# Token-order gathers in the last stage of a macaron network kernel

## The chip, the cores and the metric

The kernel runs on one core of a Trainium2 chip. The metric is device time in microseconds of one execution, as the median of several runs.

## The reference

A batch of 4 sequences of 1024 tokens, 128 features each (4096 tokens), passes through six residual stages, each with a layer norm ahead: ffn0 (a shared and a top-1 expert network), a mixture of state-space experts (mamba), ffn0 again, ffn1, attention, ffn1 again. The part that matters is ffn1:

```python
logits = x @ Wg + bg
topk_scores, topk_idx = top_k(logits, 2)
topk_scores = softmax(topk_scores)
h = tokens @ W1[e] + b1[e]
a = gelu(h) if e % 2 == 0 else silu(h)
y = a @ W2[e] + b2[e]
out = sum over the two experts of score * y
x = x + 0.5 * out
```

There are 8 experts, 128 x 512 and 512 x 128. Each token uses two of them.

## The kernel before

The activations `x` stay in on-chip memory as 32 tiles of 128 tokens, 8 groups (`NG`) of 4 tiles (`GRP`). The stages run in the order of `STAGES` (line 15). Each is made of blocks; the engines meet between two blocks, and `Bench.start` (line 84) puts a short block ahead of a block that uses new counters (semaphores), in which SP primes those that have a lead.

An ffn1 stage (`ffn1`, line 2081) normalises and scores the tokens (`prepare`), routes them (`route`, line 387) and runs `experts` (line 777). Routing sorts the 8192 token-expert pairs by expert into 71 slots (`SLOTS2`) of 128 pairs. It leaves `k.slot_token`, the token of each slot row; `k.slot_row`, the row of `y_rows` in device memory where a pair's output belongs in token order; and `k.pos`, the slot position of each pair, by choice and token tile. `k.gate` holds the score with its factor of 0.5.

In `experts` GpSimd (POOL) gathers a slot's 128 normalised rows by an indirect DMA (line 816), at most 8 slots ahead of TensorE's transpose (line 845). TensorE multiplies by W1 (line 857), VectorE adds the bias (line 937), ScalarE applies gelu or tanh (lines 903, 906), VectorE completes silu for odd experts (line 947), TensorE multiplies by W2 (line 869), and VectorE writes the output with its bias into a ring of four buffers `k.y` (line 960) once the store of four slots earlier has landed.

There are two ways to store. With `by_token` off, POOL scatters the slot's 128 rows to their places in token order by an indirect DMA (`scatter`, line 822), in turn with its gathers and 8 slots behind them. With `by_token` on, SP writes the slot as it stands, one direct DMA of 64 KB (line 838), and POOL only gathers. In both, POOL waits for all stores at the end. The first ffn1, which has attention behind it, runs with `by_token` on; the second, which has only the output stage behind it, with it off.

Who reads `y_rows` follows from that. `attend` (line 994) fetches the rows by `k.pos`: 64 indirect DMAs of 128 rows on POOL (`fetch`, line 1085), and VectorE adds them with their gates (line 1120). The final stage `store` (line 2016) takes them in token order: SP issues 16 direct loads of 256 KB (`bring_back`, line 279, DMA at 286), one for each group and choice; VectorE adds a group once its two loads are in (`take_back`, line 289, operation at 306, 8 to a group); SP stores the group to the output (line 2036).

Of the kernel before, what the change touches and what calls it, by code (L numbers as in the profile page):

```python
# [9 lines left out]
ALU = mybir.AluOpType  # L10
# [4 lines left out]
STAGES = ("ffn0", "mamba", "ffn0", "ffn1", "attn", "ffn1")  # L15

P = 128
D = 128
BATCH, SEQ = 4, 1024
TOK = BATCH * SEQ  # L20
NT = TOK // P
GRP = 4
NG = NT // GRP
# [72 lines left out]
def bcast(ap, axis, n):  # L96

    shape = list(ap.shape)
    return ap.unsqueeze(axis).to_broadcast(shape[:axis] + [n] + shape[axis:])
# [41 lines left out]
def prepare(k, router, nr, loads, keep_rows):  # L141

    with ExitStack() as stack:
        back = k.scope(stack)("back", [P, NG, k.pending, GRP, D]) if k.pending else None
        normalised(k, back, router, nr, loads, keep_rows)
# [128 lines left out]
def back_counters(k):  # L274
    k.first_added, k.added = k.counter("back_first_added"), k.counter("back_added")
    return [k.counter(f"back_returned{g}", 16) for g in range(NG)]


def bring_back(k, sp, top, back, returned):

    if not top:
        return
    kept = k.y_rows[0:TOK * top, :].rearrange("(p c t) d -> p c t d", p=P, c=top)
    for g in range(NG):
        for c in range(top):
            sp.dma_start(back[:, g, c], kept[:, c, g * GRP:(g + 1) * GRP, :]).then_inc(returned[g].sem, 16)  # L286


def take_back(k, dve, g, top, back, returned):


    if not top:
        return
    V = k.nc.vector
    dve.wait_ge(returned[g].sem, returned[g].at(top))  # L295
    if top == 1:
        xg = k.x[:, g * GRP * D:(g + 1) * GRP * D]
        V.scalar_tensor_tensor(xg, back[:, g, 0].rearrange("p j d -> p (j d)"), 0.5, xg,
                               ALU.mult, ALU.add).then_inc(k.added.sem, 1)
        dve.wait_ge(k.added.sem, k.added.at(g + 1))  # L300
        return
    for c in range(top):
        for j in range(GRP):
            t = g * GRP + j
            xt = k.x[:, t * D:(t + 1) * D]
            ins = V.scalar_tensor_tensor(xt, back[:, g, c, j, :], k.gate[:, c, t:t + 1], xt, ALU.mult, ALU.add)  # L306
        if c == 0:
            ins.then_inc(k.first_added.sem, 1)
            dve.wait_ge(k.first_added.sem, k.first_added.at(g + 1))
    ins.then_inc(k.added.sem, 1)  # L310
    dve.wait_ge(k.added.sem, k.added.at(g + 1))
# [1704 lines left out]
def store(k, S, out):  # L2016

    nc = k.nc
    top = k.pending
    returned = back_counters(k)  # L2020
    back = S("back", [P, NG, top, GRP, D])
    out_stored = k.counter("output_stored", 16)
    by_group = out.rearrange("b t d -> (b t) d").rearrange("(g j p) d -> p g j d", p=P, j=GRP)
    k.start()
    with nc.Block() as block:
        @block.vector
        def _(dve):
            for g in range(NG):
                take_back(k, dve, g, top, back, returned)

        @block.sync
        def _(sp):
            bring_back(k, sp, top, back, returned)
            for g in range(NG):
                sp.wait_ge(k.added.sem, k.added.at(g + 1))
                sp.dma_start(by_group[:, g], k.x[:, g * GRP * D:(g + 1) * GRP * D].rearrange("p (j d) -> p j d", j=GRP)
                             ).then_inc(out_stored.sem, 16)
            sp.wait_ge(out_stored.sem, out_stored.at(NG))
# [4 lines left out]
SLOTS2 = (2 * TOK + NE * (P - 1)) // P  # L2043


def macaron(nc, w, out):
    with ExitStack() as ctx:
        k = Bench(nc, ctx)
        setup(k, w)
        for i, stage in enumerate(STAGES):  # L2050
            if stage == "ffn1":
                ffn1(k, w, by_token=STAGES[i + 1:i + 2] == ("attn",))
            else:
                {"ffn0": ffn0, "attn": attend, "mamba": mamba}[stage](k, w)
        with ExitStack() as stack:
            store(k, k.scope(stack), out)

# [20 lines left out]
        experts(k, 1, SLOTS1, EARLY)  # L2078


def ffn1(k, w, by_token):

    nc = k.nc
    done = k.counter("router_biased")
    with ExitStack() as stack:
        S = k.scope(stack)
        k.w1, k.w2 = S("w1", [P, NE, FF]), S("w2", [P, NE, FB, D])
        k.b1, k.b2 = S("b1", [P, NE * FB]), S("b2", [P, NE * D])
        k.rows_in, k.gT, k.w_slot = S("rows_in", [P, 8, D]), S("gT", [P, 2, P]), S("w_slot", [P, 2, FF])
        k.inner_slot, k.hb, k.y = S("inner_slot", [P, 4, FF]), S("hb", [P, 4, FF]), S("y", [P, 4, D])  # L2090
        loads = [
            (k.w1[:, :, :], w["L1_ffn_W1"].rearrange("e d f -> d e f")),
            (k.b2[:, :], w["L1_ffn_b2"].rearrange("e d -> (e d)").unsqueeze(0).to_broadcast([P, NE * D])),
            (k.w2[:, :].rearrange("p e b d -> p (e b) d"), w["L1_ffn_W2"].rearrange("e (b p) d -> p (e b) d", p=P)),
            (k.b1[:, :], w["L1_ffn_b1"].rearrange("e (b p) -> p (e b)", p=P)),
        ]
        prepare(k, k.wg1[:, :], NE, loads, True)
        k.start()
        with nc.Block() as block:
            @block.vector  # L2100
            def _(dve):
                l3 = k.logits[:, 0:NT * NE].rearrange("p (t e) -> p t e", e=NE)
                nc.vector.tensor_tensor(l3, l3, bcast(k.bg[:, :], 1, NT), ALU.add).then_inc(done.sem, 1)
                for e in range(1, NE, 2):

                    nc.vector.tensor_scalar(k.w2[:, e], k.w2[:, e], 0.5, None, ALU.mult).then_inc(done.sem, 1)
                dve.wait_ge(done.sem, done.at(1 + NE // 2))
        done.close(1 + NE // 2)
        route(k, SLOTS2)
        experts(k, 2, SLOTS2, by_token=by_token)  # L2110


# [23 lines left out]
```

## Time and profile before

| | us |
|---|---|
| median of 3 runs | 2007.29 |
| lowest and highest | 2006.67, 2008.32 |
| the profiled execution's own time | 2008.26 |
| its span, first to last instruction | 2006.5 |
| PE (TensorE) busy | 1629.9 |
| DVE (VectorE) busy | 1364.4 |
| POOL (GpSimd) busy | 1063.1 |
| ACT (ScalarE) busy | 844.5 |

Busy times are sums over the whole span. A stage has its own limit, so they are read by stretch. In the rows, L960 is line 960 of the kernel; "out<-in" names what an operation writes and reads; "idle before", in brackets in a timeline, is time in which the engine did nothing ahead of the operation, with what ended it. "issue" is time in which the engine waited for nothing that the profile shows. PEld is TensorE's weight load. POOLq and SPq are the sequencers of those engines, which issue DMAs.

### The profile page before, as it was taken

What the parts mean: (1) busy time and instruction counts of PE and PEld (TensorE: products, weight loads), DVE (VectorE), ACT (ScalarE), POOL (GpSimd) and SP (SyncE); (2) the same over time, 40 slices, a digit from 0 to 9 for tenths busy, and PEclk for the clock granted to TensorE, in tenths of its full rate; (3) what the DMA queues carried; (4) which work ended last, traced back from release to release, by engine and by line L of the source; (5) the groups of instructions that cost most, each with busy time, mean ns of one, the idle gap of its engine ahead of it and who ended that gap; (6) DMA issues with size and microseconds to landing.
All of it is one profiled execution on the core that took longest, in us unless ns stands there. A gap on an engine that the chain in (4) does not pass through costs nothing. (4 is left out here: it accounts for less than half of the span.)

```text
span 2006.5 us, 37162 instructions
## 1 busy us (share of the span) xinstructions
PE 1629.9 (81%) x10974; PEld 1362.9 (68%) x11039; DVE 1364.4 (68%) x3042; ACT 844.5 (42%) x1874; POOL 1063.1 (53%) x1172
## 2 busy tenths in 40 slices
PE   6889943699999999999988889844997388559882
PEld 4569941488888888888875569843987166548772
DVE  4535457699999999999955545476465366664545
ACT  2213223455555555555532223213664265145541
POOL 2136624477777777677751136526441661167772
PEclk9989956799999999999997999956999589569997
DMA  7001130000000000000005001150211110401114
GB/s 226 1 23 40 41 86 0 0 1 1 1 1 1 1 1 1 1 1 1 1 1 184 1 26 42 37 179 23 63 59 44 43 36 8 137 18 51 48 50 146
DMA packets 68555, 81.59 MB, mean 41 GB/s; under 512 B 25488, under 2 KB 40752, under 8 KB 68416
## 3 DMA queue, kind: packets, MB, share of 16 engines
q1 hardware_dynamic: 54432, 51.46, 8.2%
q0 software_dynamic: 13856, 28.40, 5.0%
q8 instruction: 70, 1.15, 0.2%
q14 instruction: 69, 0.57, 0.1%
q10 hardware_dynamic: 128, 0.02, 0.0%
HBM read 54.93 MB, written 24.90 MB: 40 GB/s over the span
## 5 line engine op out<-in xcount | busy, mean ns | idle before, releaser
L816 POOL DMA_INDIRECT rows_in<-xn_rows,slot_token x188 | 198.1, 1054 | 116.7 <-PE ps L845 64.7
L1684 DVE SCALAR_TENSOR_TENSOR cv<-ps,cw,cv 128x1021 f32<-128x1021 f32 (+2 forms) x192 | 245.0, 1276 | 13.0 <-ACT cv L1586 10.5
L869 PE MATMUL ps<-w,inner_slot 128*128 x1760 | 238.9, 279 | 10.6 <-DVE y L960 7.6
L857 PE MATMUL ps<-gT,w_slot 128*128 128x128 f32 x1760 | 244.6, 283 | 2.2 <-ACT gT L891 2.0
L869 PEld LDWEIGHTS ps<-w,inner_slot 128*128 128x128 f32 x1760 | 213.6, 192 | 21.1 <-issue 18.8
L857 PEld LDWEIGHTS ps<-gT,w_slot 128*128 128x128 f32 x1760 | 219.4, 196 | 12.4 <-issue 3.7
L822 POOL DMA_INDIRECT y_rows<-y,slot_row x149 | 145.8, 978 | 115.3 <-DVE y L954 88.9
L1864 POOL TENSOR_TENSOR y<-t,sz 128x256 f32<-128x256 f32 x128 | 94.4, 737 | 187.1 <-DVE t L1728 184.2
L937 DVE TENSOR_TENSOR hb<-ps,b 128x512 f32<-128x512 f32 x142 | 98.2, 692 | 136.0 <-PE ps L857 135.8
L1464 PE MATMUL ps<-xnT,win 128*128 128x512 f32 x256 | 131.6, 639 | 21.1 <-DVE cv L1684 17.8
L1513 PE MATMUL ps<-XB,LM 128*128 128x64 f32 x1024 | 142.5, 262 | 0.0
L495 POOL TENSOR_TENSOR oh_slot<-match,tile_of 128x284 bf16<-128x284 bf16 (+1 forms) x48 | 46.5, 969 | 172.8 <-DVE match L476 172.8
L1513 PEld LDWEIGHTS ps<-XB,LM 128*128 128x128 f32 x1024 | 134.9, 192 | 0.0
L1842 POOL TENSOR_TENSOR xbc<-th,cv 128x1024 f32<-128x1024 f32 x44 | 103.8, 2358 | 44.1 <-DVE th L1689 43.9
L927 DVE COPY w_slot<-w 128x1024 f32 x78 | 54.0, 694 | 107.2 <-PE ps L861 97.5
L1592 ACT ACTIVATE th<-cv 128x1024 f32<-128x1024 f32 x64 | 67.6, 1057 | 131.7 <-POOL xbc L1842 85.4
L1708 DVE SCALAR_TENSOR_TENSOR LM<-LM,past 128x512 f32<-128x512 f32 x128 | 102.4, 800 | 17.9 <-ACT LM L1606 5.3
L1849 POOL TENSOR_TENSOR Xw<-XB,wst 128x256 f32<-128x256 f32 x128 | 106.0, 828 | 5.9 <-DVE sz L1693 4.2
L845 PE MATMUL ps<-ident,rows_in 128*128 128x128 f32 x220 | 64.4, 295 | 44.7 <-DMA rows_in<-xn_rows,slot_token 34.0
L1597 ACT ACTIVATE sz<-ps 128x256 f32<-128x256 f32 x128 | 48.5, 379 | 124.1 <-PE ps L1473 124.1
L753 ACT ACTIVATE gl<-ps 128x512 f32<-128x512 f32 x64 | 38.2, 597 | 147.6 <-PE ps L707 147.6
L896 ACT ACTIVATE gl<-ps 128x512 f32<-128x512 f32 x78 | 46.6, 598 | 124.2 <-PE ps L861 124.2
(284 smaller groups left out, 4197.3 us busy)
## 6 DMA issues: line engine op xcount, KB each, us to landing
w<-in_L_ffn_W SPq DMA_DIRECT2D x6, 2048.0 KB, 10.8
xn_rows<-xn SPq DMA_DIRECT2D x32, 256.0 KB, 3.7
back<-y_rows SPq DMA_DIRECT2D x32, 256.0 KB, 5.2
y_rows<-y SPq DMA_DIRECT2D x71, 64.0 KB, 1.5
rows_in<-xn_rows,slot_token POOLq DMA_INDIRECT x220, 2.7
y_rows<-y,slot_row POOLq DMA_INDIRECT x149, 2.3
out_x<-x SPq DMA_DIRECT2D x8, 256.0 KB, 3.5
win<-in_L_attn_in_w SPq DMA_DIRECT2D x1, 1544.0 KB, 9.4
```

Source lines behind the costliest of these rows:

```text
L816: nc.gpsimd.indirect_dma_start(k.rows_in[:, q, :], None, k.xn_rows[:, :], bass.IndirectOffsetOnAxis(ap=k.slot_token[:, s:s + 1], axis=0)). ...
L822: nc.gpsimd.indirect_dma_start(kept, bass.IndirectOffsetOnAxis(ap=k.slot_row[:, s:s + 1], axis=0), k.y[:, s % RING, :], None).then_inc(sto ...
L857: ins = nc.tensor.matmul(h1[:, u, b * P:(b + 1) * P], w[:, b * P:(b + 1) * P], k.gT[:, r, :], start=True, stop=True)
L869: ins = nc.tensor.matmul(py[:, q % 2, :], k.inner_slot[:, q % RING, b * P:(b + 1) * P], w_dn[:, ds(e * (FB * D) + b * D, D)], start=(b == ...
L937: V.tensor_tensor(k.hb[:, q, :].rearrange("p (b t) -> p b t", b=FB), h1[:, q, :].rearrange("p (b t) -> p b t", b=FB), bcast(k.b1[:, ds(e * ...
L1464: ins = nc.tensor.matmul(piece[:, half * 512:(half + 1) * 512], m.win[:, e, ZW + blk * P:ZW + (blk + 1) * P], k.xnT[:, seq * SEQ + half * ...
L1513: ins = nc.tensor.matmul(bankY[:, hd], M[:, r, h * P:(h + 1) * P], XB[:, r, hd], start=False, stop=True, skip_group_check=True)
L1684: inc(V.scalar_tensor_tensor(out, piece[:, 0:SEQ - back], m.cw[:, c, i:i + 1], out, ALU.mult, ALU.add), tap_done if i < 2 else a["conv"])
L1708: inc(V.scalar_tensor_tensor(heads(M[:, r, :]), heads(L[:, r, :]), LARGE, bcast(past[:, :], 1, MH), ALU.min, ALU.mult), b["M"])
L1842: inc(G.tensor_tensor(channels(pas, blk), th[:, :], cv[:, n % 2, :], ALU.mult), a["silu"])
L1849: inc(G.tensor_tensor(heads(Xw[:, r, :]), heads(XB[:, r, 0:ZW]), bcast(m.wst[:, c:c + MH], 2, HD), ALU.mult), b["Xw"])
L1864: inc(G.tensor_tensor(y2[:, u % 8, :], t2[:, u % 2, :], sz[:, u % 8, :], ALU.mult), b["y2"])
```

## The change

The second ffn1 runs with `by_token` on as well. The final stage then no longer loads `y_rows` in order by SP: POOL issues 64 indirect fetches by `k.pos`, for each group 4 tiles of the first choice and 4 of the second. VectorE waits for all 8 of a group, adds the four of the first choice and then the four of the second, and SP stores the group as before. Eight counters, one for each group, are new and have no lead.

```diff
--- before.py
+++ after.py
@@ -2017,20 +2017,38 @@
 
     nc = k.nc
     top = k.pending
-    returned = back_counters(k)
+    back_counters(k)
+    fetched = [k.counter(f"last_fetched{g}", 16, lead=0) for g in range(NG)]
     back = S("back", [P, NG, top, GRP, D])
     out_stored = k.counter("output_stored", 16)
     by_group = out.rearrange("b t d -> (b t) d").rearrange("(g j p) d -> p g j d", p=P, j=GRP)
     k.start()
     with nc.Block() as block:
+        @block.gpsimd
+        def _(pool):
+            for g in range(NG):
+                for c in range(top):
+                    for t in range(g * GRP, (g + 1) * GRP):
+                        nc.gpsimd.indirect_dma_start(back[:, g, c, t % GRP, :], None, k.y_rows[0:SLOTS2 * P, :],
+                                                     bass.IndirectOffsetOnAxis(ap=k.pos[:, c * NT + t:c * NT + t + 1], axis=0)
+                                                     ).then_inc(fetched[g].sem, 16)
+
         @block.vector
         def _(dve):
+            V = nc.vector
             for g in range(NG):
-                take_back(k, dve, g, top, back, returned)
+                dve.wait_ge(fetched[g].sem, fetched[g].at(top * GRP))
+                for c in range(top):
+                    if c:
+                        dve.wait_ge(k.first_added.sem, k.first_added.at(g + 1))
+                    for j in range(GRP):
+                        t = g * GRP + j
+                        xt = k.x[:, t * D:(t + 1) * D]
+                        ins = V.scalar_tensor_tensor(xt, back[:, g, c, j, :], k.gate[:, c, t:t + 1], xt, ALU.mult, ALU.add)
+                    ins.then_inc((k.added if c else k.first_added).sem, 1)
 
         @block.sync
         def _(sp):
-            bring_back(k, sp, top, back, returned)
             for g in range(NG):
                 sp.wait_ge(k.added.sem, k.added.at(g + 1))
                 sp.dma_start(by_group[:, g], k.x[:, g * GRP * D:(g + 1) * GRP * D].rearrange("p (j d) -> p j d", j=GRP)
@@ -2047,11 +2065,8 @@
     with ExitStack() as ctx:
         k = Bench(nc, ctx)
         setup(k, w)
-        for i, stage in enumerate(STAGES):
-            if stage == "ffn1":
-                ffn1(k, w, by_token=STAGES[i + 1:i + 2] == ("attn",))
-            else:
-                {"ffn0": ffn0, "attn": attend, "mamba": mamba}[stage](k, w)
+        for stage in STAGES:
+            {"ffn0": ffn0, "ffn1": ffn1, "attn": attend, "mamba": mamba}[stage](k, w)
         with ExitStack() as stack:
             store(k, k.scope(stack), out)
 
@@ -2078,7 +2093,7 @@
         experts(k, 1, SLOTS1, EARLY)
 
 
-def ffn1(k, w, by_token):
+def ffn1(k, w):
 
     nc = k.nc
     done = k.counter("router_biased")
@@ -2107,7 +2122,7 @@
                 dve.wait_ge(done.sem, done.at(1 + NE // 2))
         done.close(1 + NE // 2)
         route(k, SLOTS2)
-        experts(k, 2, SLOTS2, by_token=by_token)
+        experts(k, 2, SLOTS2, by_token=True)
 
 
 # ---- launch: one core; inputs and outputs as the reference has them ----
```

## Rows read from the trace of the kernel before

**Rows 1.** The page's first line: span of the profiled execution.

```profile
span 2006.5 us, 37162 instructions
```

**Rows 2.** Windows: us; PE, PEld, DVE, ACT, POOL busy; clock; DMA share.

```profile
1399.00:1547.00 148.00, 139.52 (x1148) 131.40 (x1147) 86.94 (x175) 88.23 (x199) 59.19 (x61) 1.00 0.21 58
1799.00:1974.00 175.00, 154.77 (x1151) 135.11 (x1149) 87.04 (x174) 88.74 (x200) 133.34 (x132) 1.00 0.17 49
```

**Rows 3.** Groups of POOL, first run: busy us, mean ns, idle before.

```profile
L816 POOL DMA_INDIRECT rows_in<-xn_rows,slot_token x71 | 69.5, 979 | 75.2 <-PE ps L845 63.8 <-POOLq L87 6.5 <-issue 4.9
```

**Rows 4.** Groups of POOL, second run of the expert stage.

```profile
L816 POOL DMA_INDIRECT rows_in<-xn_rows,slot_token x71 | 73.0, 1028 | 27.5 <-issue 20.4 <-SPq L809 6.2 <-PE ps L845 0.9
L822 POOL DMA_INDIRECT y_rows<-y,slot_row x71 | 70.0, 986 | 25.1 <-issue 17.7 <-DVE y L960 7.4
```

**Rows 5.** Waits of the second run: total us, times, longest.

```profile
PEld ps L845 <- DMA rows_in<-xn_rows,slot_token: 19.6, 37, 1.3
```

**Rows 6.** Line 960, outputs, both runs: ns min/median/max, first and last start.

```profile
L960 DVE TENSOR_TENSOR y<-ps,b x71: 282/291/293, 1399.1 to 1546.7; 128x128 f32<-128x128 f32 x71
...
L960 DVE TENSOR_TENSOR y<-ps,b x71: 282/291/293, 1799.1 to 1973.1; 128x128 f32<-128x128 f32 x71
```

**Rows 7.** Timeline of the end: start, us, engine, line, operation, idle before.

```profile
1973.08 0.29 DVE L960 TENSOR_TENSOR y<-ps,b 128x128 f32<-128x128 f32 x1 [1.03 <-PE ps L869]
1974.32 0.97 POOL L822 DMA_INDIRECT y_rows<-y,slot_row  x1 [0.30 <-issue]
1981.04 8.53 SPq L286 DMA_DIRECT2D back<-y_rows  x16
1984.35 2.31 DVE L306 SCALAR_TENSOR_TENSOR x<-back,gate,x 128x128 f32<-128x128 f32 x8 [10.98 <-DMA back<-y_rows]
1987.40 16.41 DVE L306 SCALAR_TENSOR_TENSOR x<-back,gate,x 128x128 f32<-128x128 f32 x56 [0.74 <-DMA back<-y_rows]
```

**Rows 8.** DMA issues on the page: the store by slot, us to landing.

```profile
y_rows<-y SPq DMA_DIRECT2D x71, 64.0 KB, 1.5
```

**Rows 9.** Line 947, the odd slots' operation, both runs.

```profile
L947 DVE SCALAR_TENSOR_TENSOR inner_slot<-inner_slot,hb x37: 681/682/694, 1421.9 to 1544.2; 128x512 f32<-128x512 f32 x37
...
L947 DVE SCALAR_TENSOR_TENSOR inner_slot<-inner_slot,hb x36: 681/682/750, 1822.2 to 1970.6; 128x512 f32<-128x512 f32 x36
```

**Rows 10.** Line 822, the last four scatters.

```profile
DMA to landing us min/median/max: 2.2/2.2/2.2
```

**Rows 11.** Timeline behind the first run: the attention stage begins.

```profile
1556.09 0.10 POOL L1089 MEMSET bqk<- 128x2 f32 x1 [32.32 <-POOLq L87]
...
1556.75 0.96 POOL L1085 DMA_INDIRECT back<-y_rows,pos  x1 [0.56 <-issue]
...
1565.51 0.94 POOL L1085 DMA_INDIRECT back<-y_rows,pos  x1 [0.30 <-issue]
...
1568.02 1.14 DVE L1120 SCALAR_TENSOR_TENSOR x<-back,gate,x 128x128 f32<-128x128 f32 x4 [7.54 <-DMA back<-y_rows,pos]
```

**Rows 12.** Timeline, from routing to the second run of the experts.

```profile
1784.52 0.23 DVE L520 TENSOR_TENSOR slot_row<-erow,rt 128x71 uint32<-128x71 f32 x1
1785.25 1.28 ACT L918 ACT_TABLE_LOAD   x1 [6.06 <-PEq L403]
1785.90 1.08 POOL L816 DMA_INDIRECT rows_in<-xn_rows,slot_token  x1 [6.17 <-SPq L809]
```

**Rows 13.** Line 1085, fetches of the attention stage, and their landing.

```profile
L1085 POOL DMA_INDIRECT back<-y_rows,pos x64: 940/944/1082, 1556.8 to 1658.9; - x64
...
DMA to landing us min/median/max: 2.4/2.5/3.3
```

**Rows 14.** Line 2036, stores of the output.

```profile
DMA to landing us min/median/max: 2.3/3.5/6.8
```

**Rows 15.** Timeline, attention stage: a fetch beside adds.

```profile
1592.95 2.33 DVE L1120 SCALAR_TENSOR_TENSOR x<-back,gate,x 128x128 f32<-128x128 f32 x8
...
1594.16 0.94 POOL L1085 DMA_INDIRECT back<-y_rows,pos  x1 [0.30 <-issue]
```

## The prediction

> **What bounds the kernel now.** I read the windows of the two runs of the top-2 expert stage first, because the kernel before holds both forms of it: the first run stores its outputs slot by slot, the second scatters them. The execution's span is 2006.5 us [rows 1]. Over the 70 slots from the first output to the last, GpSimd (POOL) is busy 59 of 148 us in the first run and 133 of 175 us in the second, at the same full TensorE clock of 1.00 [rows 2]. The reader is to see that the same slots take longer where POOL also scatters.
>
> Next the groups of POOL. In the first run it has 71 gathers and idles 63.8 us until TensorE has used up a row buffer: it is ahead [rows 3]. In the second it has 71 gathers and 71 scatters of about 1 us each, and its idle time is nearly all "issue", 0.30 us behind each; the wait for TensorE is down to 0.9 us [rows 4]. The table of waits has the other end: TensorE's weight load now waits 19.6 us for gathered rows [rows 5]. So POOL paces the second run: 175.0 us over 132 of its instructions is 1.33 us each, two to a slot, with some slack at the end, where only scatters are left. In outputs written by VectorE: 1399.1 to 1546.7 against 1799.1 to 1973.1 [rows 6], that is 147.6 against 174.0 us, 2.11 against 2.49 us a slot.
>
> The end follows from the timeline. Last output copy over at 1973.37, last scatter issued at 1974.32, first load of the last stage at 1981.04, adds from 1984.35 to 2003.81 [rows 7], each group's store behind its adds. Sixteen direct loads are issued in 8.53 us and the adds, once they run, have no gap, so VectorE bounds that stage. From the last output copy to the end: 2006.5 - 1973.37 = 33.1 us.
>
> **The change, part by part.**
> *Removed scatters, added stores.* 71 scatters leave POOL; 71 direct stores on SP replace them, each 1.5 us to landing [rows 8], shorter than the 2.11 us of a slot, and SP has no other work there. VectorE's wait for a stored buffer is four slots back, so the store is hidden; without that cover it would add at most 1.5 us a slot. POOL then has gathers alone and runs ahead, as in the first run. What is late next is the round of TensorE, VectorE and ScalarE. I take the first run's pace: 174.0 - 147.6 = **-26.4 us**. The slots differ in kind by one: 37 odd-expert slots in the first run, 36 in the second, and an odd slot has one more VectorE operation, of 0.68 us [rows 9]; so I put the ends at -25.7 and -27.1.
>
> *Last output to first fetch.* Before, the last scatter was issued at 1974.32 and lands 2.2 us after [rows 10], at 1976.5; the next stage's first transfer starts at 1981.04 [rows 7]. The wait, the end of one block, the short block that primes new counters and the start of the next are 4.5 us. The new stage primes the same one counter (its eight new ones start at zero). The same boundary behind the first run took from 1547.0 + 1.5 = 1548.5 to 1556.09 [rows 8, 11], 7.6 us, with sixteen counters to prime. The shortest block boundary near is 1784.75 to 1785.25, 0.5 us, and two of them make 1.0 [rows 12]. I take 4.5 (the same boundary), ends 1.0 and 7.6. POOL's first indirect transfer started 0.65 us behind ScalarE's first instruction there, 1785.90 against 1785.25 [rows 12]: +0.65, ends 0 and 0.65. With the store's landing, 1.5, the first fetch starts 6.7 us after the last output.
>
> *The fetches.* The sixteen direct loads leave; 8 groups x 2 choices x 4 tiles = 64 indirect fetches of 128 rows come, all on POOL, one behind the other, with nothing beside them. This is on the path in full. The attention stage makes the same 64: 940 ns at least, 944 in the median [rows 13], with 0.30 us of issue ahead of it [rows 15]. Eight in a row start from 1556.75 to 1565.51: 8.76/7 = 1.25 us each [rows 11]. 63 x 1.25 = **78.8 us** from the first start to the last. Ends: 0.94 + 0.30 = 1.24 (78.1) and POOL's 1.33 of the second run (83.8).
>
> *Behind the last fetch.* Landing 2.5 us after its start (rows 13; the group fetched up to 1565.51 was added from 1568.02, rows 11), at most 3.3. Then eight adds, 2.3 us, as the first eight of [rows 7]; the other 56 lie beside the fetches, since a group is fetched in 8 x 1.25 = 10.0 us and added in 2.3. They cost nothing while the fetches are the slower. Then the last store: before, 2006.5 - 2003.81 = 2.7 us from the last add to the end, with a best landing of 2.3 [rows 14]; ends 2.3 and 2.7.
>
> *Sum.* From the last output to the end: 6.7 + 78.8 + 2.5 + 2.3 + 2.7 = 93.0 us, against 33.1: +59.9. With the 26.4 saved: **+33.5 us**. Span 2040.0. The profiled execution took 2008.26 us, 1.76 over its span, and the median of the runs is 2007.29; I add the difference to the median: 2040.8 us. All low ends together give 5.9 less, all high ends 3.1 + 5.0 + 0.8 + 0.7 = 9.6 more: 2035 to 2050.
>
> **Two rules weighed.** The fetch at 1594.16 took 0.94 us, with 0.30 before it, while VectorE was in the middle of eight of the same adds, 1592.95 to 1595.28 [rows 15]. So the adds don't hold POOL up, and the sum has nothing for it. The Trainium skill, SBUF — State Buffer, "Who interferes with whom", says that a VectorE instruction with two SBUF inputs contends with a GpSimd instruction that reads SBUF, the later one waiting. These adds have two SBUF inputs and a fetch reads its indices from SBUF; by that rule rival 2 would hold, and row 15 doesn't show it.
> Every one of the 64 fetches occupied POOL at least 0.94 us for 64 KB [rows 13]. The Trainium skill, DMA: Bandwidth & Descriptors, "Anatomy of one DMA — SWDGE (gpsimd) path", calls descriptor generation small and says that many descriptors can be emitted before the cost shows; that is rival 3.
>
> **Rivals.**
> 1. *The second run keeps its pace.* Something other than POOL's two transfers a slot makes it 2.49 us. Then nothing is saved: +59.9, 2067 us. For it: TensorE is busy 154.8 us in the second run and 139.5 in the first. Against it: the counts of TensorE, VectorE and ScalarE agree to three instructions, and only POOL's is doubled, 132 against 61 [rows 2]; a matmul that is issued late shows as longer. 0.03.
> 2. *Adds hold the fetches up.* Seven groups' adds lie beside fetches; if POOL stood still for each, 7 x 2.3 = 16.1 us more: 2057 us. Against it row 15. 0.04.
> 3. *The other side: fetches flow at the rate of the data.* If POOL only handed fetches on, the stage would be bound by VectorE as before, and the end would come at 2006.5 - 26.4 - 1.0 = 1979 in span (the 1.0 is 7.7 us from last output to first load, now 6.7), 1980 us in the median. It decides at a pitch of 1.25 - 33.5/63 = 0.72 us a fetch; below it the kernel gains. 64 fetches at 0.94 or more, and as many gathers in the expert stage, speak against it. 0.02.
> That the stores don't do what they say is no rival: the first run does them in the same trace.
>
> **How the numbers follow.** The forecast has 0.90, the rivals 0.03, 0.04 and 0.02, and 0.01 is left. The range is the forecast's own bounds, 2035 to 2050, which leaves out the rivals' 0.09. A measurement of this kernel can tell 0.2%, 4 us, from no change. Faster only by rival 3: 0.02; within 0.2%, the rest: 0.01; slower, the forecast and rivals 1 and 2: 0.97.
>
> **What would show each step.** Right: 71 stores on SP in the second run, first to last output in about 148 us, POOL idle there for TensorE; 64 fetches in the last stage 1.25 us apart, VectorE waiting for them in every group, some 7 us at a time, and the chain that ended last made of POOL and its issue. Wrong: outputs still 2.49 us apart (rival 1); fetches longer than 0.94, or gaps over 0.30, where adds run (rival 2); a pitch near 0.7 (rival 3); or more than 7.6 us between the last store's landing and the first fetch.

## The result, and the profile after

The changed kernel takes 2044.37 us in the median of 8 runs (2042.89 to 2046.05), the kernel before 2006.98 us beside it (2005.84 to 2009.19). The ratio is 1.0187, 95% interval 1.0176 to 1.0198: slower by 37.4 us. The forecast was 2040.8 us, within 2035 to 2050. The profiled execution took 2048.41 us, with a span of 2046.7.

The page of the changed kernel, its first line and the chain that ended last. Before, that chain began at SP's loads; now it is a row of fetches.

```profile
span 2046.7 us, 37202 instructions
...
POOL 3%; issue 1%; DMA 0%; DVE 0%; POOLq 0%; DVEq 0%; PEldq 0%
POOL back L2032 3%; DMA back<-y_rows,pos 0%; DVE x L2047 0%; POOLq L2026 0%; DVEq L2026 0%; PEldq L2026 0%
```

First the gain. The windows of the second run, from its first to its last output (columns as in rows 2):

```profile
1802.00:1951.00 149.00, 140.82 (x1152) 132.06 (x1150) 86.47 (x174) 88.76 (x200) 60.07 (x61) 1.00 0.21 59
```

Its outputs (line 960), and its one group of POOL:

```profile
L960 DVE TENSOR_TENSOR y<-ps,b x71: 283/291/293, 1802.2 to 1950.8; 128x128 f32<-128x128 f32 x71
```

```profile
L816 POOL DMA_INDIRECT rows_in<-xn_rows,slot_token x71 | 69.9, 985 | 75.0 <-PE ps L845 64.3 <-POOLq L403 6.2 <-issue 4.6
```

The outputs take 148.6 us where they took 174.0 [rows 6], and POOL idles 64.3 us for TensorE: the row is almost that of the first run before [rows 3]. TensorE is busy 140.8 us with 1152 instructions, where 1151 took 154.8 before [rows 2].

Then the loss. The last stage's fetches and adds in the groups of that stretch (1950 to 2047):

```profile
L2032 POOL DMA_INDIRECT back<-y_rows,pos x64 | 60.9, 952 | 51.3 <-PEq L2026 32.1 <-issue 19.2
L2047 DVE SCALAR_TENSOR_TENSOR x<-back,gate,x 128x128 f32<-128x128 f32 x64 | 18.5, 350 | 74.4 <-DMA back<-y_rows,pos 74.1
```

The reader is to see VectorE's 74.1 us of waiting for fetched rows beside 18.5 us of work, and POOL's 64 x (0.95 + 0.30) us, with no idle time of another kind between them. POOL's other idle time, 32.1 us, lies ahead of the first fetch: the rest of the expert stage and the boundary.

The two ends of the stage, from the timeline:

```profile
1950.77 0.29 DVE L960 TENSOR_TENSOR y<-ps,b 128x128 f32<-128x128 f32 x1 [1.03 <-PE ps L869]
1960.03 0.95 POOL L2032 DMA_INDIRECT back<-y_rows,pos  x1 [32.13 <-PEq L2026]
1961.28 0.95 POOL L2032 DMA_INDIRECT back<-y_rows,pos  x1 [0.30 <-issue]
```

```profile
2039.20 0.94 POOL L2032 DMA_INDIRECT back<-y_rows,pos  x1 [0.30 <-issue]
2041.64 2.31 DVE L2047 SCALAR_TENSOR_TENSOR x<-back,gate,x 128x128 f32<-128x128 f32 x8 [7.59 <-DMA back<-y_rows,pos]
2043.98 0.37 SPq L2054 DMA_DIRECT2D out_x<-x  x1
```

The last output copy ended at 1951.06. Term by term against the prediction's sum, in us:

| | forecast | measured | off by |
|---|---|---|---|
| first to last output, less 174.0 | -26.4 | 148.6 - 174.0 = -25.4 | +1.0 |
| last output to first fetch | 6.7 | 1960.03 - 1951.06 = 9.0 | +2.3 |
| first to last fetch | 78.8 | 2039.2 - 1960.0 = 79.2 | +0.4 |
| last fetch to the adds | 2.5 | 2041.64 - 2039.20 = 2.4 | -0.1 |
| eight adds | 2.3 | 2.3 | 0 |
| last add to the end | 2.7 | 2046.67 - 2043.95 = 2.7 | 0 |
| less the end before | -33.1 | -33.1 | |
| sum | +33.5 | +37.1 | +3.6 |

The medians differ by 37.4. The two profiled executions differ by 40.2 in span; the other 3.1 us are there already at the second run's first output, 1802.2 against 1799.1 [rows 6], ahead of everything that was changed. In the other executions below that output starts anywhere in some microseconds too (1800.4 and 1803.6 in two of them), so these 3.1 us belong to the execution and not to the change.

### The profile page after: what moved, and what is told of

Read it like the earlier page. It is cut to its first block and busy times, and to the rows that moved or that the text cites. A ratio compares the mean times of both kernels' runs of the same rounds, so it can differ in the third digit from the quotient of the medians.

```text
span 2046.7 us, 37202 instructions
## 1 busy us (share of the span) xinstructions
PE 1617.5 (79%) x10974; PEld 1360.2 (66%) x11039; DVE 1364.8 (67%) x3042; ACT 845.2 (41%) x1874; POOL 1052.4 (51%) x1165
## 5 line engine op out<-in xcount | busy, mean ns | idle before, releaser
L869 PEld LDWEIGHTS ps<-w,inner_slot 128*128 128x128 f32 x1760 | 213.5, 192 | 29.2 <-issue 27.1
L822 POOL DMA_INDIRECT y_rows<-y,slot_row x78 | 76.1, 975 | 90.8 <-DVE y L954 89.6
L1586 ACT ACTIVATE cv<-ps,cb,cw 128x1024 f32<-128x1024 f32 x64 | 77.1, 1205 | 44.9 <-PE ps L1464 39.3
```

Source lines behind the costliest of these rows:

```text
L869: ins = nc.tensor.matmul(py[:, q % 2, :], k.inner_slot[:, q % RING, b * P:(b + 1) * P], w_dn[:, ds(e * (FB * D) + b * D, D)], start=(b == ...
L1586: inc(A.activation(cv[:, n % 2, :], piece[:, :], ACT.Identity, scale=m.cw[:, c, TAPS - 1:TAPS], bias=m.cb[:, c:c + 1]), a["started"])
```

## The experiments

My theory had two parts that add up: the scatters paced the second run, and each fetch of the last stage is 1.25 us of path. The rivals were those of the prediction: the pace is not POOL's, adds hold the fetches up, the data set the pace of a fetch. The boundary of 9.0 us in place of 6.7 was open. In the first four experiments the kernel before ran at 2008.70 us, 1.7 over the 2006.98 beside the changed kernel, so where an experiment is compared with the changed kernel, the trace is read beside the time.

**One half: stores by slot alone.**

```diff
-                ffn1(k, w, by_token=STAGES[i + 1:i + 2] == ("attn",))
+                ffn1(k, w, by_token=True)
```

The last stage is that of the kernel before.

> One half alone: the second ffn1 stores slot by slot, and the last stage still loads by 16 direct DMAs on SP. Left out: the rows are then in slot order, so the last stage adds rows that belong to other tokens; the amount of work and of data is the same. Theory A (POOL's scatters paced the second run): first to last output 148.6 us in place of 174.0, from the last output to the first load 8.3 us in place of 7.7, so 2007.0 - 25.4 + 0.6 = 1982 us. Theory B (rival 1, the pace is not POOL's and the changed kernel's 148.6 us comes from something else): about 2007 us.

Measured: 1984.47 us in the median of 4 runs, with the kernel before at 2008.70; ratio 0.9872, interval 0.9855 to 0.9888. Its outputs:

```profile
L960 DVE TENSOR_TENSOR y<-ps,b x71: 281/291/293, 1803.6 to 1952.3; 128x128 f32<-128x128 f32 x71
```

1952.3 - 1803.6 = 148.7 us. Theory A holds, rival 1 falls. The first load starts at 1960.89:

```profile
1952.28 0.29 DVE L960 TENSOR_TENSOR y<-ps,b 128x128 f32<-128x128 f32 x1 [1.03 <-PE ps L869]
1960.89 5.12 SPq L286 DMA_DIRECT2D back<-y_rows  x11
```

That is 8.3 us behind the last output copy (over at 1952.57), on SP, with the last stage of the kernel before. By the prediction's terms it would be 1.5 + 4.5 = 6.0 us. So the 2.3 us that the prediction lacks are here already, with the stores by slot and without a fetch.

**The other half: fetches alone.** The changed kernel, with this undone:

```diff
-        experts(k, 2, SLOTS2, by_token=True)
+        experts(k, 2, SLOTS2, by_token=by_token)
```

with `by_token` off in the second ffn1, so that POOL scatters.

> The other half alone: the second ffn1 scatters as before, and the last stage fetches by 64 indirect DMAs. Left out: the rows are in token order there, so the fetches by slot position bring rows of other tokens; the work is the same. Theory A (the fetches stand on the path in full): from the last output to the end 8.3 + 79.2 + 2.4 + 2.3 + 2.8 = 95.0 us against 33.1, so 2007.0 + 61.9 = 2069 us. POOL's drain ahead of the stage should be 3.6 us as before, since it follows the scatters. A rival (the fetches cost what they cost only because POOL has come out of a long idle time): less than 1.25 us a fetch, under 2060 us.

Measured: 2070.28 us beside 2008.70, ratio 1.0300, interval 1.0283 to 1.0317. The two halves are -24.2 and +61.6 us; together +37.4, the whole change. Within the intervals of some 3 us each they simply add up. Line 2032 in this kernel, and the boundary:

```profile
L2032 POOL DMA_INDIRECT back<-y_rows,pos x64: 940/944/1067, 1983.0 to 2061.8; - x64
```

```profile
1974.33 0.29 DVE L960 TENSOR_TENSOR y<-ps,b 128x128 f32<-128x128 f32 x1 [1.03 <-PE ps L869]
...
1982.96 0.98 POOL L2032 DMA_INDIRECT back<-y_rows,pos  x1 [6.42 <-PEq L2026]
```

78.8 us from the first to the last, though POOL comes straight from its scatters here: the rival of a POOL out of a long idle time falls. Behind the scatters the first fetch starts 8.3 us after the last output copy, and the prediction's terms give that too: 7.7 us to the first load before, and 0.65. POOL's drain is 3.57 us there, as in the kernel before.

**Half the fetches.**

```diff
-                for c in range(top):
+                for c in range(1):
                     for t in range(g * GRP, (g + 1) * GRP):
...
-                dve.wait_ge(fetched[g].sem, fetched[g].at(top * GRP))
+                dve.wait_ge(fetched[g].sem, fetched[g].at(GRP))
...
-                        ins = V.scalar_tensor_tensor(xt, back[:, g, c, j, :], k.gate[:, c, t:t + 1], xt, ALU.mult, ALU.add)
+                        ins = V.scalar_tensor_tensor(xt, back[:, g, 0, j, :], k.gate[:, c, t:t + 1], xt, ALU.mult, ALU.add)
```

> The changed kernel with the 32 fetches of the first choice alone; the adds of the second choice use the same rows. Left out: the second choice's rows. Theory A (each fetch is 1.25 us of path): 32 x 1.25 = 40.0 us less than the changed kernel, 2004 us, about the kernel before. A group is then fetched in 5.0 us and added in 2.35, still hidden. A rival (part of the stage is bound by the adds or the stores of the output): less than 35 us gained.

Measured, one run: 2004.04 us, 40.3 less than the changed kernel. 32 x 1.25 = 40.0. In the traces, which the 1.7 us between the series don't touch, the fetches take 39.2 us from the first to the last in place of 79.2, and from the first fetch to the end it is 47.4 us in place of 86.6. Half the fetches cost half, down to a group of 5 us:

```profile
L2032 POOL DMA_INDIRECT back<-y_rows,pos x32: 940/944/1095, 1954.9 to 1994.1; - x32
```

```profile
1992.10 2.32 DVE L2047 SCALAR_TENSOR_TENSOR x<-back,gate,x 128x128 f32<-128x128 f32 x8 [2.64 <-DMA back<-y_rows,pos]
1997.27 2.31 DVE L2047 SCALAR_TENSOR_TENSOR x<-back,gate,x 128x128 f32<-128x128 f32 x8 [2.85 <-DMA back<-y_rows,pos]
```

VectorE still waits about half the time.

**No add beside a fetch.**

```diff
             for g in range(NG):
                 dve.wait_ge(fetched[g].sem, fetched[g].at(top * GRP))
+            for g in range(NG):
                 for c in range(top):
```

> The changed kernel, with VectorE waiting for all 64 fetches ahead of its first add, so that no add lies beside a fetch. Theory A (adds are hidden and don't slow the fetches): first to last fetch start stays at 79.2 us, and seven groups of adds, 7 x 2.35 = 16.4 us, come onto the path: 2061 us. Rival 2 (adds hold fetches up): the fetches get faster by what the adds took, up to 16 us, and the time stays near 2044 us.

Measured: 2060.97 us in the median of 4 runs, ratio 1.0257 to the kernel before, interval 1.0240 to 1.0274; 16.6 us over the changed kernel, with the 1.7 between the two series in them. In the traces it is 101.9 us from the first fetch to the end in place of 86.6, 15.2 more: 15.8 of adds laid bare, less 0.6 at the fetches. Line 2032, and the adds:

```profile
L2032 POOL DMA_INDIRECT back<-y_rows,pos x64: 940/944/947, 1956.3 to 2034.9; - x64
```

```profile
2034.92 0.94 POOL L2032 DMA_INDIRECT back<-y_rows,pos  x1 [0.30 <-issue]
2037.56 17.89 DVE L2048 SCALAR_TENSOR_TENSOR x<-back,gate,x 128x128 f32<-128x128 f32 x64 [90.22 <-DMA back<-y_rows,pos]
```

78.6 us of fetches against 79.2 with adds beside them. The adds were hidden and cost the fetches next to nothing: rival 2, at 16.1 us, falls. A little is left of it. In the changed kernel three of the 64 fetches took 1.07 us, each of them while adds ran, as here:

```profile
1981.23 2.35 DVE L2047 SCALAR_TENSOR_TENSOR x<-back,gate,x 128x128 f32<-128x128 f32 x8 [7.58 <-DMA back<-y_rows,pos]
...
1982.55 1.07 POOL L2032 DMA_INDIRECT back<-y_rows,pos  x1 [0.30 <-issue]
```

Without adds beside them none took over 0.947. In the other traces of this stage, too, every fetch of over 1 us lies beside adds: one to three in each of five of them, at 1.06 to 1.10 us, and none in the others. So adds can hold a fetch up, by 0.12 to 0.15 us, seldom.

**What sets the price of a fetch: rows, bytes or the instruction.** 64 rows of 512 bytes in place of 128:

```diff
-nc.gpsimd.indirect_dma_start(back[:, g, c, t % GRP, :], None, k.y_rows[0:SLOTS2 * P, :],
-    bass.IndirectOffsetOnAxis(ap=k.pos[:, c * NT + t:c * NT + t + 1], axis=0)
+nc.gpsimd.indirect_dma_start(back[0:64, g, c, t % GRP, :], None, k.y_rows[0:SLOTS2 * P, :],
+    bass.IndirectOffsetOnAxis(ap=k.pos[0:64, c * NT + t:c * NT + t + 1], axis=0)
... (and the adds on 64 partitions)
```

> The changed kernel with 64 rows of 512 bytes in each of the 64 fetches in place of 128; adds on 64 partitions. Left out: the other 64 tokens of each tile get no last update. Theory A (POOL's time for a fetch goes by rows, one descriptor each): POOL's 0.95 us falls towards 0.5, the pitch to about 0.8 us, the time to about 2044 - 64 x 0.45 = 2015 us. Theory B (a fixed cost for each instruction): the pitch stays at 1.25 us, 2044 us.

128 rows of 256 bytes:

```diff
-nc.gpsimd.indirect_dma_start(back[:, g, c, t % GRP, :], None, k.y_rows[0:SLOTS2 * P, :],
+nc.gpsimd.indirect_dma_start(back[:, g, c, t % GRP, 0:64], None,
+    k.y_rows[0:SLOTS2 * P, :].rearrange("r (h d) -> (r h) d", h=2),
... (and the adds on 64 columns)
```

> The changed kernel with 128 rows of 256 bytes in each fetch in place of 512; adds on 64 columns. Left out: the other 64 columns get no last update, and the rows fetched are others. Theory A (POOL's time goes by descriptors, not by bytes): the pitch stays at 1.25 us and the time at 2044 us. Rival 3's kin (the data set the pitch): a pitch near 0.8 us, about 2015 us.

Measured, one run each: 2043.31 and 2045.78 us. Line 2032 in the first and in the second:

```profile
L2032 POOL DMA_INDIRECT back<-y_rows,pos x64: 893/899/916, 1958.2 to 2034.1; - x64
```

```profile
L2032 POOL DMA_INDIRECT back<-y_rows,pos x64: 940/944/996, 1958.3 to 2037.0; - x64
```

Half the bytes save nothing, half the rows 0.045 us of 0.944. The kernel before took 2008.65 us beside them, so they are 34.7 and 37.1 us over it, where the whole change is 37.4. I had expected the time to go by rows, and that is wrong: nearly all of it is a fixed cost of the instruction. (A straight line through the two points leaves 0.85 us for no rows at all, an estimate; fewer than 64 rows were not run.) Rival 3, the data as the pace, which the pitch of 1.25 us speaks against, falls with it.

**The boundary.** The trace also holds records of instructions that are not counted as busy. Those around the boundary, in us (start, length):

```
                                  kernel before      changed kernel
wait for the last store over      1976.58            1952.64
POOL DRAIN                        1976.90  3.57      1952.96  5.85
engines met, new counter primed   to 1981.0          to 1959.4
first DMA of the last stage       1981.04 (SP)       1960.03 (POOL)
```

The drain, an instruction at the end of a block ahead of the meeting of the engines, is most of the boundary, and it is 2.28 us longer behind the stores by slot. The 2.3 us that the prediction lacked are there. Priming counters, by which I had explained the 7.6 us behind the first run, is little: the drain there runs from 1548.84 for 5.85 us, and from its end until the engines have met, at 1556.0, are 1.3 us with sixteen counters, against 0.6 us with one. I listed POOL's drains with the number of indirect DMAs since the one before: 62 gave 5.11 us, 71 gave 5.85, 142 gave 3.57. Two theories: a price for each DMA, or a drain that is short straight behind a scatter. The edit for 16 more gathers (41 and 57 have only that number changed):

```diff
+                for s in range(16):
+                    if s >= 4:
+                        pool.wait_ge(k.extra[s % 4].sem, k.extra[s % 4].at(s // 4))
+                    nc.gpsimd.indirect_dma_start(k.unused[:, s % 4, :], None, k.xn_rows[:, :],
+                                                 bass.IndirectOffsetOnAxis(ap=k.slot_token[:, s:s + 1], axis=0)
+                                                 ).then_inc(k.extra[s % 4].sem, 16)
... (POOL then waits for all of them, ahead of its wait for the stores)
```

> The changed kernel, with 16 more gathers on POOL into an unused tile behind the gathers of the second run, in its idle time (the last gather starts 26 us ahead of the end, 16 take 40 us at one landing for every four or 20 at the issue's pace, so they may reach the end of the stage). POOL's drain at the end of the run was 5.85 us behind 71 indirect DMAs, 5.58 behind 64, 5.11 behind 62, and 3.57 behind 142. Theory C (the drain takes time for each indirect DMA since the last drain, about 0.067 us each over 1.1): 87 give 6.9 us. Theory D (the drain is long because POOL had been idle, short where it comes straight behind a scatter): 5.1 us or less.

> The same with 41 more gathers, 112 in all. They take about 51 us, so that they end some 25 us behind the last output and the stage is longer by that. Theory C (by count, without end): the drain is 8.6 us. Theory C' (by count, but the count starts again somewhere below 142, so that 142 leaves about 37): it is either 8.6 us or far below 5.8, by where it starts again. Theory D: 3.6 us, as behind the 142.

> The changed kernel with 57 more gathers on POOL behind those of the second run, 128 indirect DMAs in all since the last drain. The drain took 0.082 us for each of 71, 87 and 112, but 3.6 us behind 142. Theory C' with its turning point above 128: 128 x 0.082 = 10.5 us. With its turning point between 112 and 128: about 2 to 3 us (142 left 3.57 us, that is 43 by the same price, 14 fewer would leave 29).

Measured, one run each: 2046.22, 2082.08 and 2089.93 us. The drains behind the second run, in us:

```
indirect DMAs since the last drain    62    71    87    112   128   142
drain                                5.11  5.85  7.16  9.20  5.28  3.57
for each                             0.082 0.082 0.082 0.082 0.041 0.025
```

Theory D falls: with 41 more the last of them starts only 2.8 us ahead of the drain, as a scatter does, and the drain is the longest of all. Theory C holds up to 112: from 62 to 112 a drain costs 0.082 us for each indirect DMA since the last one, where 0.067 over 1.1 us was expected. The 128 gave 5.28 us, which is neither the 10.5 nor the 2 to 3 that were expected. Between 112 and 128 something starts the count again.

The ends of the programs give more points, since a drain follows the last fetches too. It ends 5.29 us behind the last of 64 fetches, with 64 rows, 128 rows or half the bytes in each: so it goes by the instruction. It ends 3.57 us behind the last of 32, 0.11 each. In the changed kernel as one block, described next, 71 gathers and 64 fetches share one drain, which ends 5.86 us behind the last of these 135. So 128 and 135 cost what 64 and 71 do. The 142 of the kernel before, at 3.57 us, don't fit that, and the 64 fetches of the attention stage give 5.58, 0.3 over the price. Why, the runs don't say; what starts the count again stays open.

**The boundary taken away.** With the last stage in the same block as the experts no engine has to meet another, and the drain leaves the path. In the kernel before:

```diff
         def _(sp):
...
+            if last:
+                for q in range(RING):
+                    sp.wait_ge(stored[q].sem, stored[q].at((slots - q + RING - 1) // RING))
+                bring_back(k, sp, top, back, returned)
+                for g in range(NG):
+                    sp.wait_ge(k.added.sem, k.added.at(g + 1))
+                    sp.dma_start(by_group[:, g], k.x[:, g * GRP * D:(g + 1) * GRP * D].rearrange("p (j d) -> p j d", j=GRP)
+                                 ).then_inc(out_stored.sem, 16)
+                sp.wait_ge(out_stored.sem, out_stored.at(NG))
...
             rounds(dve, slots, LEADS, RING, step, reader(mybir.EngineType.DVE))
+            for g in range(NG if last else 0):
+                take_back(k, dve, g, top, back, returned)
... (and the last stage's own block is left out)
```

> The kernel before, with the last stage put into the block of the second run of the experts: SP waits for the last scatters itself, loads, and stores; VectorE adds behind its outputs. No engines meet in between, so POOL's drain of 3.6 us (1976.9 to 1980.5) is off the path. Theory A (the drain is on the path of that boundary): the first load starts at once behind the landing of the last scatter, 4.3 us earlier than before, 2007.0 - 4.3 = 2002.7 us. Theory B (the loads have to wait as long for something else, or code of the longer block costs as much): 2007 us.

In the changed kernel POOL's fetches, VectorE's adds and SP's stores were moved into the block in the same way.

> The same done to the changed kernel: POOL fetches in the experts' block as soon as the last store has landed. Theory A: POOL's drain of 5.85 us and the meeting of the engines, 1952.8 to 1960.0, go: 2044.4 - 7.2 = 2037.2 us. Theory B (a drain's work, once for each indirect DMA, is then done at another place of the path, by a slower fetch or a longer end): 2044 us, or above 2040.

Measured: the kernel before in one block takes 2003.62 us in the median of 11 runs, beside 2007.05 of 15; ratio 0.9983, interval 0.9974 to 0.9992. Timeline:

```profile
1974.03 0.97 POOL L828 DMA_INDIRECT y_rows<-y,slot_row  x1 [0.30 <-issue]
1976.42 8.43 SPq L286 DMA_DIRECT2D back<-y_rows  x16
1979.80 2.31 DVE L306 SCALAR_TENSOR_TENSOR x<-back,gate,x 128x128 f32<-128x128 f32 x8 [6.71 <-DMA back<-y_rows]
```

The first load is 2.4 us behind the last scatter, where it was 6.7 [rows 7]. From the last output copy to the end are 28.4 us in place of 33.1. The changed kernel in one block takes 2036.95 us, ratio 1.0150 to the kernel before, interval 1.0134 to 1.0166; that is 7.4 us less than 2044.37:

```profile
L979 DVE TENSOR_TENSOR y<-ps,b x71: 281/291/292, 1800.3 to 1946.8; 128x128 f32<-128x128 f32 x71
```

```profile
1945.28 2.19 SPq L851 DMA_DIRECT2D y_rows<-y  x3
...
1946.83 0.29 DVE L979 TENSOR_TENSOR y<-ps,b 128x128 f32<-128x128 f32 x1 [1.03 <-PE ps L888]
1949.51 0.94 POOL L842 DMA_INDIRECT back<-y_rows,pos  x1 [25.43 <-DMA y_rows<-y]
1950.76 0.94 POOL L842 DMA_INDIRECT back<-y_rows,pos  x1 [0.30 <-issue]
```

The first fetch is 2.4 us behind the last output copy, where it was 9.0. Theory A holds in both: what a drain does is not done later on the path. In the changed kernel in one block it is done at the very end: the drain is over at 2035.32, 0.3 us before the last store is seen to have landed. The block takes the drain and the meeting of the engines away together; no run took away one alone. Nor need all of the 7.4 us be the boundary: from the last output copy to the end are 88.9 us in place of 95.6, 6.7 less, while the outputs took 146.5 us in place of 148.6, for which no run gives a reason. The kernel before in one block is the fastest version that computes the whole reference, by 3.4 us, and owes nothing to the change.

## Why the prediction was right, and where it was off

*Stores by slot give the first run's pace.* Right in the mechanism: 25.4 us against 26.4, and the half alone gave 24.2 in the medians. The last 1.0 us is just outside the ends of 25.7 to 27.1, which allowed only for one odd slot. What makes it, no run tells.

*64 fetches at 1.25 us, one behind the other, in full on the path.* Right: 79.2 us against 78.8, and with half of them 40.0 us go. The 0.4 us over the forecast are mostly the three fetches of 1.07 us. The 0.94 us belong nearly all to the instruction: half the rows save 0.045, half the bytes nothing.

*Last output to first fetch.* This step missed its size, 9.0 against 6.7 us, and by its cause. The landing of 1.5 us and the 0.65 us until POOL starts came as put down; the 4.5 us of the boundary did not. The prediction took the boundary behind the scatters as the same boundary and explained the 7.6 us behind the first run by sixteen counters to prime. Both the row of 7.6 us [rows 8, 11] and the 4.5 us [rows 7, 10] hold a drain of POOL, 5.85 and 3.57 us. Behind a run that stores by slot it follows 71 indirect DMAs, as in the first run: that boundary was the nearer one. Its 7.6 us less the 0.7 for fifteen more counters, with 1.5 and 0.65, are 9.05. The 7.6 us were the upper end, so the range held. Why the 142 indirect DMAs of the kernel before leave a shorter drain than 71 is not shown.

*Landing, adds, last store.* Right to 0.1 us each.

*Adds beside fetches.* The prediction put nothing for them, by one fetch that ran at full speed beside adds. Three of 64 took 0.12 us more, and the rival of 16.1 us is refuted: one row was too few for "the adds don't hold POOL up", but right for the sum. The Trainium skill, SBUF — State Buffer, "Who interferes with whom", says that a VectorE instruction with two SBUF inputs contends with a GpSimd instruction that reads SBUF. The traces bear out the direction, as every fetch of over 1 us in the last stage overlapped adds, and without adds there is none.

*The pace of a fetch.* Each took 0.94 us of POOL and 0.30 of issue, whatever the bytes, and no two overlap. The Trainium skill, DMA: Bandwidth & Descriptors, "Anatomy of one DMA — SWDGE (gpsimd) path", calls descriptor generation small and says that many descriptors can be emitted before the cost shows. The traces disagree with the first, if POOL's 0.94 us are that, and agree with the second: 64 rows more cost 0.045 us.

*The signs.* What was expected was seen: 71 stores on SP, POOL idle for TensorE, VectorE waiting 7.6 to 7.8 us ahead of each group of adds behind the first, and a chain made of POOL and its issue.

## What to carry to other kernels

An indirect DMA here cost its engine 0.94 us, and half the rows saved a twentieth of it. So count the instructions on the path, not the rows: moving 71 scatters out of a stage that they paced was worth 25 us, but 64 fetches at a place where nothing runs beside them cost 62 more than the direct loads. The fetches would have to lie beside other work, as in the attention stage, for the exchange to pay; no run here tried that. Where two stages meet at a barrier, look at what the engines have to finish there, and whether the second could start on its own semaphores instead.

## What the runs showed of the hardware that I had not expected

- A drain of POOL behind indirect DMAs takes 0.082 us for each since the last drain, for 62 to 112 of them; 128 and 142 gave 5.28 and 3.57 us. With 64 it ended 5.29 us behind the last of them, also with half the rows or half the bytes.
- An indirect fetch with 64 rows occupies POOL for 0.899 us, one with 128 rows for 0.944, and one with half the bytes for 0.944.
- VectorE's adds with two operands on chip lengthened at most three fetches of the last stage in a run, by 0.12 to 0.15 us.
